# A graph attention kernel: the adjacency transposed on the host and cast to bytes by the DMA, without turning matmuls

**Profile.** How to read it: one execution, slowest core, us unless ns; L and a number is a source line. 1 busy time by engine, 2 the same in 40 slices (tenths; PEclk the granted TensorE clock), 3 DMA queues, 4 the chain that set the end, 5 groups by cost and what they waited for, 6 DMA issues and landing times.

```text
span 2078.0 us, 49359 instructions
## 1 busy us (share of the span) xinstructions
PE 1964.9 (95%) x16000; PEld 1882.2 (91%) x16000; DVE 1732.0 (83%) x2883; ACT 1387.1 (67%) x3313; POOL 649.8 (31%) x1164
## 2 busy tenths in 40 slices
PE   5799999999999999998999989999999999999997
PEld 3798999989999899998999989999899998999987
DVE  2677889878898788987889878898888977899997
ACT  4765757667576775767757686576866668566754
POOL 4340524415143240523406233051332414234000
PEclk9899999999999999999999999999999999999999
DMA  4736401173011830127210371114701156000100
GB/s 108 159 60 132 93 2 47 47 163 72 2 50 45 175 61 17 41 56 172 47 32 27 68 173 32 33 32 83 170 16 38 37 100 155 2 22 11 42 21 31
DMA packets 76893, 138.89 MB, mean 67 GB/s; under 512 B 5952, under 2 KB 55872, under 8 KB 76608
## 3 DMA queue, kind: packets, MB, share of 16 engines
q0 software_dynamic: 18432, 67.12, 18.7%
q1 hardware_dynamic: 58176, 68.30, 10.3%
HBM read 185.60 MB, written 16.91 MB: 97 GB/s over the span
## 4 chain that ended last, share of the span: by engine, by line
PE 73%; DVE 9%; DMA 9%; issue 6%; ACT 2%; POOL 2%; DVEq 0%; SPq 0%; POOLq 0%; ACTq 0%
PE acc L819 19%; PE acc L821 18%; PE acc L820 18%; PE ps_w L781 10%; DMA adj_in<-in_adj 8%; PE ps_a L757 5%; DVE g_lo L420 4%; DVE g_full L405 3%; PE ps_h L769 2%; POOL rstd L371 1%; ACT g_hi L662 1%; DMA x_in<-in_x 1%; PE acc L781 0%; PE ps_h L802 0%; POOL vareps L369 0%
## 5 line engine op out<-in xcount | busy, mean ns | idle before, releaser
L819 PE MATMUL acc<-v_hi,g_hi 128*128 128x258 f32 x4096 | 1223.4, 299 | 36.1 <-DVE g_lo L420 23.1
L821 PE MATMUL acc<-v_hi,g_lo 128*128 128x258 f32 x4096 | 1165.1, 284 | 0.0
L820 PE MATMUL acc<-v_lo,g_hi 128*128 128x258 f32 x4096 | 1163.3, 284 | 0.0
L662 ACT ACTIVATE g_hi<-g_full 128x1024 fp32r<-128x1024 f32 x512 | 542.1, 1059 | 538.5 <-PE acc L821 484.6
L819 PEld LDWEIGHTS acc<-v_hi,g_hi 128*128 128x128 f32 x4096 | 782.3, 191 | 52.4 <-DVE g_lo L420 30.2
L420 DVE TENSOR_TENSOR g_lo<-g_full,g_hi 128x1024 fp32r<-128x1024 f32 x512 | 625.5, 1222 | 195.7 <-ACT g_hi L662 188.4
L820 PEld LDWEIGHTS acc<-v_lo,g_hi 128*128 128x128 f32 x4096 | 783.1, 191 | 2.2
L405 DVE SCALAR_TENSOR_TENSOR g_full<-beta_b,r_col,adj_t 128x512 f32<-128x512 f32 x1024 | 738.4, 743 | 51.8 <-DMA beta_b<-beta_rows 15.6
L821 PEld LDWEIGHTS acc<-v_hi,g_lo 128*128 128x128 f32 x4096 | 780.5, 191 | 0.0
L369 POOL TENSOR_TENSOR vareps<-moment,eps 128x1 f32<-128x1 f32 x256 | 126.4, 494 | 774.8 <-DVE moment L438 773.0
L781 PE MATMUL ps_w<-wcat,hcol 128*128 128x258 f32 x960 | 250.4, 383 | 0.0
(11 more groups left out here) (65 smaller groups left out, 1382.6 us busy)
## 6 DMA issues: line engine op xcount, KB each, us to landing
adj_in<-in_adj POOLq DMA_DIRECT2D x128, 512.0 KB, 5.3
x_in<-in_x SPq DMA_DIRECT2D x128, 128.0 KB, 2.1
xres<-in_x SPq DMA_DIRECT2D x32, 512.0 KB, 6.2
out_x<-xres SPq DMA_DIRECT2D x32, 512.0 KB, 3.4
beta_b<-beta_rows SPq DMA_DIRECT2D x16, 768.0 KB, 5.1
beta_b<-beta_rows SPq DMA_DIRECT2D x16, 256.0 KB, 4.5
wcat<-in_L_gnn_W SPq DMA_DIRECT2D x2, 256.0 KB, 8.3
g_full<-in_L_gnn_a SPq DMA_DIRECT2D x2, 256.0 KB, 8.6
```

The source lines that it names most:

```text
L662: nc.scalar.activation(g_hi[:, s % GS, :, :], g_full[:, s % GS, :, :], ACT.Copy).then_inc(g_hi_made, 1)
L819: nc.tensor.matmul(acc[t][:, 0:FW], hi, v_hi[:, kt, :], start=(kt == 0), stop=False)
L820: nc.tensor.matmul(acc[t][:, 0:FW], hi, v_lo[:, kt, :], start=False, stop=False)
L821: ins = nc.tensor.matmul(acc[t][:, 0:FW], lo, v_hi[:, kt, :], start=False, stop=(kt == T - 1))
```

**Timings so far.**

| | before |
|---|---|
| time, median of 3 | 2080.92 us (2078.97 to 2085.67) |
| profiled execution, its span | 2078.0 us |
| TensorE busy | 1964.9 us (95%) |
| VectorE busy | 1732.0 us (83%) |
| ScalarE busy | 1387.1 us (67%) |
| GpSimd busy | 649.8 us (31%) |
| HBM read, written | 185.60 MB, 16.91 MB |

**Reference program.**

```python
def attention_layer(h, adj, W, a):            # x: (8, 2048, 256), adj: (8, 2048, 2048) int32
    Wh = jnp.einsum('bnf,fo->bno', h, W)
    f1, f2 = Wh @ a[:256], Wh @ a[256:]
    e = leaky_relu(f1[:, :, None] + f2[:, None, :], 0.2)
    e = jnp.where(adj == 0, NEG, e)
    return jnp.einsum('bij,bjo->bio', softmax(e, axis=-1), Wh)

h = jnp.maximum(_layernorm(x, axis=-1), 0.0)
x = x + attention_layer(h, adj, W0, a0)
h = jnp.maximum(_layernorm(x, axis=-1), 0.0)
x = x + elu(attention_layer(h, adj, W1, a1))
```

**Change tried.** The host stores `adj` as (graph, chunk of i, j within its tile, tile of j, i within the chunk), still int32. GpSimd's queue loads a chunk of it straight into `adj_t` as bytes, in four transfers, without `adj_in`, the turning matmuls, ScalarE's copies and the identities in bf16. VectorE reads the bytes without a stride. The first graph's chunks are loaded before and during the opening; later a chunk of `adj_t` is loaded anew once VectorE has made the last weights from it. The two PSUM banks that took the turned rows become second accumulators of the tiles 0 and 1 in every second chunk, and ScalarE copies the accumulators out in the order 2, 3, 0, 1.

```diff
--- before.py
+++ after.py
@@ -58,8 +56,10 @@
     FW = F + 2
     FV = F + 1
     XS = 4
+    FS = 2
+    KEEP_ORDER = (2, 3, 0, 1)
     GS = 2
-    NS = 2
+    PIECES = 4
 
 
 
...
@@ -97,8 +90,7 @@
             return ctx.enter_context(nc.semaphore(name))
 
 
-        adj_t = sb("adj_t", [P, 2, NQ, N], U16)
-        adj_in = sb("adj_in", [P, NS, N], BF16)
+        adj_t = sb("adj_t", [P, 2, NC, T, CH], U8)
         xres = sb("xres", [P, 2, T, F])
         x_in = sb("x_in", [P, XS, F])
         hrow = sb("hrow", [P, 2, F])
...
@@ -107,12 +99,11 @@
         v_hi = sb("v_hi", [P, T, FW], F32R)
         v_lo = sb("v_lo", [P, T, FW], F32R)
         beta_b = sb("beta_b", [P, N])
-        g_full = sb("g_full", [P, GS, 2, CH])
+        g_full = sb("g_full", [P, FS, 2, CH])
...
@@ -141,14 +132,17 @@
         alone = sb("alone", [P, TC], U8)
         rden = sb("rden", [P, TC])
 
-        acc = [pb(f"acc{t}", [P, 512]) for t in range(TC)]
+        banks = [pb(f"acc{t}", [P, 512]) for t in range(TC + 2)]
         ps_h = pb("ps_h", [P, K2, P + P])
         ps_w = pb("ps_w", [P, 512])
-        ps_a = [pb(f"ps_a{h}", [P, NQ // 2, P]) for h in range(2)]
-
-
-        lead_h = [acc[t][:, :].rearrange("p (k i) -> p k i", k=K2) for t in range(2)]
-        lead_w = [acc[2 + t] for t in range(2)]
+
+
+        def acc(c, t):
+
+            return banks[t + TC * (c % 2)] if t < 2 else banks[t]
+
+        lead_h = [banks[t][:, :].rearrange("p (k i) -> p k i", k=K2) for t in range(2)]
+        lead_w = [banks[2 + t] for t in range(2)]
         lead_col = [expy[:, i, :].rearrange("p (k i) -> p k i", k=K2) for i in range(2)]
 
         setup_dma = sem("setup_dma")
...
@@ -341,13 +320,18 @@
 
         @block.gpsimd
         def _(pool):
-            def adj_load(graph, t):
-                j = 16 * graph + t
-                wait(pool, adj_turned, 2 * (j - NS) + 2)
-                pool.dma_start(adj_in[:, t % NS, :], adj_rows[graph, t, :, :]).then_inc(adj_loaded[t % NS], 16)
-
-            adj_load(0, 0)
-            adj_load(0, 1)
+            def adj_load(graph, parity, c):
+                each = T // PIECES
+                for i in range(PIECES):
+                    kts = slice(each * i, each * i + each)
+                    pool.dma_start(adj_t[:, parity, c, kts, :], adj[graph, c, :, kts, :]).then_inc(adj_loaded[c], 16)
+
+            def adj_load_behind(ph, graph, c):
+
+                pool.wait_ge(g_made, COLS * ph.p + T * (c + 1))
+                adj_load(graph, ph.parity, c)
+
+            adj_load(0, 0, 0)
             nc.gpsimd.memset(ones[:], 1.0)
             nc.gpsimd.memset(minus_half[:], -0.5)
             nc.gpsimd.memset(eps[:], EPS)
...
@@ -377,15 +359,22 @@
 
             def phase(ph):
                 for s in range(STEPS):
-                    for graph, t in adj_jobs(ph, s):
-                        adj_load(graph, t)
+                    c, q = s // NQ, s % NQ
+                    if ph.first and q == NQ // 2:
+
+                        pool.wait_ge(adj_loaded[c], 16 * PIECES)
+                        adj_load(1, 1, c)
+                    if ph.frees_for is not None and q == 0 and c:
+                        adj_load_behind(ph, ph.frees_for, c - 1)
+                    if ph.rest_for is not None and s == 0:
+                        adj_load_behind(ph.prev, ph.rest_for, NC - 1)
                     if ph.next is not None and s in TILE_AT:
                         tile_rstd(ph.next.p, TILE_AT[s])
 
             for t in range(T):
                 tile_rstd(0, t)
-                if t % 4 == 3 and t // 4 + NS < TC:
-                    adj_load(0, t // 4 + NS)
+                if t % 4 == 3 and t // 4 + 1 < NC:
+                    adj_load(0, 0, t // 4 + 1)
             program(pool, phase)
 
 
...
@@ -395,16 +384,16 @@
 
                 m, i = kt // 2, kt % 2
                 if kt == 0:
-                    dve.wait_ge(adj_kept, 32 * ph.graph + 8 * c + 8)
+                    dve.wait_ge(adj_loaded[c], 16 * PIECES * (ph.graph + 1))
                     dve.wait_ge(beta_in_012 if c < NC - 1 else beta_in_3, 16 * (ph.p + 1))
                     dve.wait_ge(factors_made, ph.p + 1)
                 if i == 0:
 
-                    wait(dve, g_lo_made, STEPS * ph.p + NQ * c + m - GS + 1)
-                byte = adj_t[:, ph.parity, m, CH * c:CH * c + CH].bitcast(U8)[:, i:2 * CH:2]
+                    wait(dve, g_lo_made, STEPS * ph.p + NQ * c + m - FS + 1)
                 nc.vector.scalar_tensor_tensor(
-                    out=g_full[:, m % GS, i, :], in0=beta_b[:, CH * c:CH * c + CH],
-                    scalar=r_col[:, ph.odd, kt:kt + 1], in1=byte, op0=ALU.max, op1=ALU.mult).then_inc(g_made, 1)
+                    out=g_full[:, m % FS, i, :], in0=beta_b[:, CH * c:CH * c + CH],
+                    scalar=r_col[:, ph.odd, kt:kt + 1], in1=adj_t[:, ph.parity, c, kt, :],
+                    op0=ALU.max, op1=ALU.mult).then_inc(g_made, 1)
 
             def edge_weights_ahead(ph, s, i):
 
...
@@ -673,12 +654,12 @@
                 late, at = before(ph, c)
                 if late is not None:
                     act.wait_ge(out_made if late.layer else x1_made, 16 * late.graph + 4 * at + 4)
-                for t in range(TC):
+                for n, t in enumerate(KEEP_ORDER):
                     if t < TC - 1:
                         act.wait_ge(acc_done, 3 * k + t + 1)
                     else:
                         act.wait_ge(pair_done, NQ * (k + 1))
-                    nc.scalar.activation(acc_sb[:, t, :], acc[t][:, 0:FW], ACT.Copy).then_inc(acc_kept, 1)
+                    nc.scalar.activation(acc_sb[:, t, :], acc(c, t)[:, 0:FW], ACT.Copy).then_inc(acc_kept, 1)
 
             def elu(ph, c, q):
                 k = NC * ph.p + c
...
@@ -745,19 +720,6 @@
 
         @block.tensor
         def _(pe):
-            def adj_turn(graph, t, h):
-
-                j = 16 * graph + t
-                if h == 0:
-                    pe.wait_ge(adj_loaded[t % NS], 16 * (8 * graph + t // 2 + 1))
-                wait(pe, adj_kept, 2 * j + h - 1)
-                for m in range(NQ // 2):
-                    for i in range(2):
-                        kt = NQ * h + 2 * m + i
-                        ins = nc.tensor.matmul(ps_a[h][:, m, :], adj_in[:, t % NS, P * kt:P * kt + P],
-                                               ident_b[:, i, :], start=(i == 0), stop=(i == 1))
-                ins.then_inc(adj_turned, 1)
-
             def tile_turn(n, t, lead=0):
                 j = 16 * n + t
                 bank = lead_h[t % 2] if lead else ps_h
@@ -813,12 +775,14 @@
                         pe.wait_ge(v_lo_made, NQ * ph.p + q + 1)
                 for t in range(TC):
                     if kt == 0:
-                        wait(pe, acc_kept, 4 * (NC * ph.p + c) + t - 3)
+
+                        k = NC * ph.p + c
+                        wait(pe, acc_kept, 4 * (k - 2 if t < 2 else k - 1) + KEEP_ORDER.index(t) + 1)
                     hi = g_hi[:, q % GS, i, P * t:P * t + P]
                     lo = g_lo[:, q % GS, i, P * t:P * t + P]
-                    nc.tensor.matmul(acc[t][:, 0:FW], hi, v_hi[:, kt, :], start=(kt == 0), stop=False)
-                    nc.tensor.matmul(acc[t][:, 0:FW], hi, v_lo[:, kt, :], start=False, stop=False)
-                    ins = nc.tensor.matmul(acc[t][:, 0:FW], lo, v_hi[:, kt, :], start=False, stop=(kt == T - 1))
+                    nc.tensor.matmul(acc(c, t)[:, 0:FW], hi, v_hi[:, kt, :], start=(kt == 0), stop=False)
+                    nc.tensor.matmul(acc(c, t)[:, 0:FW], hi, v_lo[:, kt, :], start=False, stop=False)
+                    ins = nc.tensor.matmul(acc(c, t)[:, 0:FW], lo, v_hi[:, kt, :], start=False, stop=(kt == T - 1))
                     if kt == T - 1 and t < TC - 1:
                         ins.then_inc(acc_done, 1)
                 if i == 1:
...
@@ -873,9 +832,14 @@
     nc = bacc.Bacc("TRN2", target_bir_lowering=False, num_devices=1)
     arrays, args = {}, []
     for name in _INS:
-        a = np.ascontiguousarray(inputs[name])
+        a = np.asarray(inputs[name])
         if name.endswith("_a"):
             a = a.reshape(-1)
+        if name == "adj":
+
+            b, n, _ = a.shape
+            a = a.reshape(b, n // CH, CH, n // P, P).transpose(0, 1, 4, 3, 2)
+        a = np.ascontiguousarray(a)
         arrays[f"in_{name}"] = a
         args.append(nc.dram_tensor(f"in_{name}", a.shape, mybir.dt.from_np(a.dtype), kind="ExternalInput").ap())
     shape = arrays["in_x"].shape
```

More of the change, by code:

```diff
@@ L24 @@
 F32R = mybir.dt.float32r
-BF16 = mybir.dt.bfloat16
 U8 = mybir.dt.uint8
-U16 = mybir.dt.uint16
 ACT = mybir.ActivationFunctionType
@@ L31 @@
 P = 128
+CH = 512
 SLOPE = 0.2
@@ L42, in __init__ @@
         self.prev = self.next = None
-        self.late_adj = None
-        self.early_adj = None
+        self.frees_for = None
+        self.rest_for = None
         self.first = isinstance(p, int) and p == 0
@@ L50, in gat_kernel @@
     T = N // P
-    CH = 512
     NC = N // CH
```

(29 more changed lines are left out.)

**Outcome.** The edit saved 5.9% of the run time.

| | before | after |
|---|---|---|
| time, median (lowest to highest) | 2079.94 us (2076.18 to 2085.67) | 1958.48 us (1957.66 to 1961.07) |
| span of the profiled execution | 2078.0 us | 1957.3 us |
| TensorE busy / idle | 1964.9 / 113.1 us | 1836.4 / 120.9 us |
| VectorE busy | 1732.0 us | 1724.0 us |
| ScalarE busy | 1387.1 us | 1251.6 us |

The ratio is 0.9411, 95% interval 0.9392 to 0.9431: 121 us faster. The forecast was 1,896 us with a range of 1,866 to 1,930, that is 184 us faster. The direction was right, and 63 us of the gain didn't come.

A forecast was written before the change was run, and what follows sets the result against it. TensorE was taken to bound the kernel, with VectorE right behind. 24 us less for each of about 7.75 graphs (186 us), plus 4 us from the accumulator wait, less about 5 us for GpSimd, gave 1,896 us, range 1,866 to 1,930.

The forecast's parts named there:

- TensorE bounds the kernel, and at most 202 us can go: TensorE, busy 95% of the span, sets the time; 163.0 us of turning matmuls and 38.6 us of waiting can go.
- VectorE stands right behind: Not all of the 202 us is gained, since VectorE was busy 93% of a stretch without turning.
- the 3.2 of the forecast: A graph's 16 turning steps take about 3.2 us each once freed: 2.7 us of VectorE work plus a chunk's end.
- A graph falls from 248 us to 224 us: 48 steps of 3.6 us and 16 of 3.2 us: 24 us less for each of about 7.75 graphs, 186 us.
- The 3.6 us: Length put on a graph's other 48 steps, beside a 140 us stretch without turning with 40 steps of 3.5 us.
- The accumulator wait gives 4 us: TensorE's 11.8 us wait for accumulators may shrink, giving another 4 us.
- GpSimd's issuing of four transfers in a row costs 5 us: GpSimd issues four transfers in a row ahead of a normalisation, which gives back about 5 us.
- the DMA keeps up: The DMA should keep up: same bytes read, half as many written, in an equal number of transfers.
- The way to end slower: Casting to bytes far costlier than to bf16: at six times, about 2,350 us; slower had chance 0.02.

**Why the direction was right and the size was not.**

A step makes the edge weights of two tiles of neighbours and multiplies them; 32 steps are a phase, and a graph has 64 steps, of which 16 turned adjacency before.

**The main cause.** The kernel became 121 us faster (2079.94 to 1958.48 us) because the turning of the adjacency left TensorE's order of work: its matmuls, and its wait for the rows that they turned. The runs price both. With three quarters of the turning matmuls left out, and transfers and copies kept, the kernel took 54 us less and TensorE was busy 79.2 us less, 53 ns for each of 1,488, so about 109 us for all 2048. With all matmuls kept and only the transfers shortened, the kernel took 46 us less. ScalarE's 150 us of copies of the turned rows are no part of this account: both of these runs kept them, and TensorE's list of waits before names none for them; but no run left out the copies alone. The two prices together, about 155 us, are above the 121 us that came, mainly since TensorE's wait for VectorE's weights grew by 46 us.

**TensorE bounds the kernel, and at most 202 us can go.** The forecast took 163.0 us of turning matmuls and 38.6 us of waiting for their rows as the most that could go. That was right in kind and mis-sized in both terms, in opposite ways. The 163.0 us of the turning rows is the time in which any of these matmuls was in flight, with the tail of the last one in each group of eight under the next product; what goes when they go is their distance, 53 ns by the run and 57 ns by the trace and not 80, so about 109 to 117 us. The wait for rows was priced at its 38.6 us; shortening the transfers took 30.2 us of it and with that 18.8 us of busy time, because the clock in those steps rose from 0.96 to 1.00. By the account of the two traces TensorE lost 128.5 us of busy time and 38.6 us of this wait, 167 us instead of 202. What of the 128.5 us goes beyond the distances fits the higher clock in the steps that had turned (0.96 to 1.00); no run splits it. As a bound this was 35 us too high, but the time of the forecast was added up another way, from the length of a graph.

**VectorE stands right behind.** The forecast had 186 us of the 202 gained, so VectorE would take 16 back. The mechanism was right, its size was not. TensorE's wait for VectorE's weights rose from 23.1 to 69.2 us, 46 us. With two of 24 products left out of the changed kernel, 122 us of TensorE at most, it became only 68 us faster, of which the lower clock explains a part. The 16 steps of a graph that had turned fell from 4.36 to 3.57 us each, not to the 3.2 of the forecast, with VectorE busy 94% of a phase's last quarter: 2.7 us of products and subtraction is only the regular part of a step. That the end of a chunk and the first low values of the next phase, which lie in the same steps, fill the rest is read from the program and not tested.

**A graph falls from 248 us to 224 us: this is the step that failed.** The forecast put a graph after the change at 48 steps of 3.6 us and 16 steps of 3.2 us, 24 us less than now. Measured were 16.2 us less, 252.5 to 236.3 us. The 48 other steps took 3.73 us (6 us more a graph than forecast), the 16 freed ones 3.57 us (another 6 us), and a graph took 4.5 us more before than the 248 that were assumed.

The 3.6 us came from a poor sample. The stretch from 1820 to 1960 us of the kernel before, with 40 steps at 3.5 us, wasn't a fair sample: its steps run from 24 of one phase to 31 of the next, so 16 of the 40 are the light last quarter of a phase (3.4 us a step, where the other 24 took 3.7), where a graph has 16 in 64; and from start to start the 40 steps took 142.6 us, not 140. The 48 steps counted over whole graphs took 3.81 us before and 3.73 us after. The true difference was 16.2 us for each of six graphs and 33.4 us for the first, 131 us in all, where 186 us had been forecast; the other 9 us that are missing went in the opening. A better sample lay in the same trace: the last phase but one (layer 1 of the last graph but one), which held no turning, took 115.9 us in both kernels. It gives 232 us for two phases, close to the 236.3 us measured.

**The accumulator wait gives 4 us.** It gave nothing that can be told from noise: with one accumulator set and the old order of the copies put back the kernel took 1959.66 us beside 1958.48 us. The wait was real (12.4 us), but the one for VectorE's weights filled its place.

**GpSimd's issuing of four transfers in a row costs 5 us, and the DMA keeps up.** The loss was there with another cause. The transfers kept up with the chunks that need them, but they were no longer spread: four in a row fill the DMA engines, and the tile of x that VectorE waits for lands 7.5 us after its issue, where the median tile takes 2.9, so that VectorE stands for 3.2 us, once in each of six phases. With the transfers cut to a quarter and issued in the same places the kernel took 12 us less. The forecast looked at whether the adjacency would arrive in time, not at who shares the engines with it.

**The opening was left out.** With 4 MB of adjacency ahead of the weights and the first tiles of x, the first subtraction started at 78.4 us instead of 69.0, 9.4 us of loss. With the first graph's adjacency loaded later it started at 59.2 us, and the kernel took 1944.59 us, 14 us less.

**The way to end slower didn't come.** Casting to bytes cost a packet 309 ns, where casting to bf16 cost 337: these transfers read the same bytes, and the halved write changed little.

Open stays how the 46 us of waiting for VectorE divide among the weights' own chain, the late x and the two end-of-chunk steps; no run cut VectorE's work, and none took ScalarE's copies away alone.

**What to carry to other kernels.**

Price removed matmuls by the distance between their starts, price a wait of TensorE with the clock beside it, and take the rate of what is left from whole periods of the schedule, or from a whole period that already lacks the work, and never from a window whose ends fall where they will. When small transfers are gathered into large ones, ask which other transfer waits behind them, in the opening above all. And where two engines stand as near each other as here (94% and 88% busy), don't count on all of what is taken off one: in the one run that tested it 56% came.

**What the runs showed of the hardware.**

Waits in the turning steps (33 of them, 4.2 us at most) cost more than themselves: shortening the transfers took 30.2 us of waiting and 18.8 us of matmul time, with the granted clock of the whole run at 0.992 for 0.984. Turning matmuls of 128 columns in bf16, each with its own weight load, started 57 ns apart. A tile of x issued behind 4 MB of adjacency landed 7.5 us after its issue, where the median tile took 2.9 us. A transfer from int32 took 337 ns a packet into bf16 and 309 ns into bytes, with the same bytes read and half written. VectorE read bytes at a stride of one or two in the same 743 ns.
